# A second bank for the eighth expert's output, and the last layer's steps moved ahead of the scores

## The chip, the cores and the metric

The kernel runs on one core of one Trainium2 chip. The metric is the device time of one execution in microseconds, as the median over several runs. A profile is one execution of its own, with its own time.

## The reference

For each of 8 batches of 256 tokens with 128 features (`x`) and 64 context rows, four layers follow each other, each with a layer norm in front and a residual behind:

```
x = x + cross_attention_0(layernorm(x), ctx)        # 16 heads of 8; key padding and per-query masks
x = x + experts(layernorm(x))                       # 8 experts, 128 -> 512 -> 128, all of them computed
x = x + cross_attention_1(layernorm(x), ctx)        # 16 heads of 8; one mask
x = x + channel_mix(layernorm(x))

experts:      sum over e of  g_e * (relu(x W1_e + b1_e) W2_e + b2_e),   g = sigmoid(x Wg + bg) where over 0.5, else 0
channel_mix:  xr, xk = mixes of x and x one token earlier
              sigmoid(xr Wr) * (relu(xk Wk)^2 Wv)
```

## The kernel before

**Tiles.** Everything is kept transposed: 128 features on the partitions, the 256 tokens of a batch in the free dimension. `x` (all batches) and all weights stay in SBUF. The experts' products run in split precision: each of the two products is three matmuls (`hidden` L545 to L547, `expert_out` L557 to L559) of 128x128 by 128x256 in fp32r, a rounded part and a remainder. The relu is taken by ScalarE (`relu_first`, L803), the remainder by VectorE (`relu_second`, L1050). Norms, query, output and channel mix products are fp32 (two matmul instructions each in the trace).

**Turns.** `in_turns` (L99) writes eleven turns, here called turn 0 to turn 10: turn 0 holds only the first attention of batch 0; turn n (1 to 8) holds the experts of batch n-1 (`f`), and beside them the first attention of batch n (`a1`, up to turn 7), the second attention of batch n-2 (`a2`, from turn 2) and the channel mix of batch n-3 (`a3`, from turn 3); then come turn 9 (second attention of batch 7, channel mix of batch 6, no experts) and turn 10 (channel mix of batch 7). Turns 4 to 7 are a hardware loop.

**Positions.** A turn has 64 positions (`FFN`, L51). With experts each position is three matmuls: hidden steps of expert e+1 alternate with output steps of expert e, four each, and the output of expert 7 (positions 60 to 63) follows that of expert 6 (56 to 59) with no hidden step between. The steps of the other layers are hung on positions by tables (`FIRST`, `SECOND`, `LAST`, L57 to L61), and every engine walks through the same positions in the same order. So each engine's order is written out by hand, and an engine that waits holds all that stands behind it. The semaphores tie the engines together.

**Experts' output.** Expert e's output goes to `y_ps` (bank `expert_out`) for all eight. `expert_out` (L551) waits at its first product for `s_t`, the gating of expert e-1 out of the same bank. `gated_expert` (L1059) on VectorE multiplies by the gate and adds the bias (L1069); GpSimd adds experts 1 to 6 into `acc` (L1198); at expert 7 VectorE adds `acc` to `x` (L1066), gates expert 7 (L1069) and adds it (L1074), which raises `s_x2`. The second attention's mean product at position 2 of the next turn waits for `s_x2`.

**Attention.** Mean, variance (ScalarE: square, Ln, Exp), query product; the query is scaled and split in two parts (ScalarE L763, VectorE L992), and SP copies the parts in three transfers to the stacked operand (`stack_queries`, L341). The scores by query (L476) need these copies and give the row maxima (VectorE, L997), which are turned, copied by SP (`stack_max`), and used in the scores by key (L494), the exponentials (ScalarE, L775), the sums and values (L504, L509), the division (reciprocal L1009) and the projection (L515). Ahead of the first scores by query TensorE runs constant products whose result is not used (L464): 12 in each of the turns 1 to 8 (`IDLE_BY_QUERY`); in turns 0, 9 and 10 other constant products (L579) stand at several positions.

**Channel mix, the last layer.** Mean product, centring (VectorE L971), square (ScalarE L747), variance product, Ln and Exp (L752, L754), normalising (L980), two mixes (`mix_in`, L1080 and L1082), `mix_r` (L565) and the sigmoid's denominator (ScalarE L810, L812), `mix_k` (L570), relu (L816), square and reciprocal on VectorE (`mix_square`, L1087 and L1089), `mix_v` (L574), `mix_out` (L1094, L1096), and SP's store of the batch (L380). Its five products share one PSUM bank with the gate products of the experts (`wB_ps`): each waits for ScalarE's copy of the gate (L797), and the next gate product waits until the last layer's step has left the bank (`free_gate_bank`, L685).

Of the kernel before, what the change touches and what calls it, by code (L numbers as in the profile page):

```python
# [51 lines left out]
for _e in range(E):  # L52
# [8 lines left out]
LAST = dict(mean1=26, var1=29, scale1=34, mix_r=37, mix_k=42, mix_v=45)  # L61
# [27 lines left out]
def last_batch(b):  # L89

    return isinstance(b, int) and b == B - 1

# [66 lines left out]
def build(nc, ctx, a, out):  # L159
# [59 lines left out]
    y_ps, wB_ps = y_bank[:, 0:T], wB_bank[:, 0:T]  # L219
    rH = [sb(f"reluH{i}", [P, HC, T], F32R) for i in range(2)]  # L220
# [62 lines left out]
    def _(sp):  # L283
# [57 lines left out]
        def stack_queries(c, b):  # L341
            for part, h in ((0, 0), (2, 0), (1, 1)):
# [8 lines left out]
        def turn(f, a1, a2, a3):  # L351
            for at_pos in range(POSITIONS):
                if a1 is not None:
# [6 lines left out]
                    if at_pos == FIRST["query"] + 1:  # L360
                        stack_queries(at[0], a1)
# [9 lines left out]
                if a2 is not None:  # L371
                    if at_pos == SECOND["by_key"][3] + 2:
                        stack_next_keys(at[1], a2)
                    if at_pos == SECOND["query"] + 1:
                        stack_queries(at[1], a2)
# [11 lines left out]
    def _(pe):  # L387
# [163 lines left out]
        def expert_out(b, e, c):  # L551
# [5 lines left out]
            nc.tensor.matmul(y_ps, w2H[:, e, cols], rH[e % 2][:, c, :], start=c == 0, stop=False)  # L557
            nc.tensor.matmul(y_ps, w2H[:, e, cols], rL[e % 2][:, c, :], start=False, stop=False)  # L558
            mm = nc.tensor.matmul(y_ps, w2L[:, e, cols], rH[e % 2][:, c, :], start=False, stop=c == HC - 1)  # L559
# [25 lines left out]
        def turn(f, a1, a2, a3):  # L585
            idle = IDLE_AT_START if a1 is not None else IDLE_AFTER_EXPERTS if a2 is not None else IDLE_AT_END
            idle_bank = wB_bank if a1 is not None else hp[1]
            for at_pos in range(POSITIONS):
# [4 lines left out]
                if f is not None:  # L593
# [10 lines left out]
                    else:  # L604
# [4 lines left out]
                        expert_out(f, e, c)  # L609
# [21 lines left out]
                if a3 is not None:  # L631
                    last_layer(at_pos, a3, f)
# [58 lines left out]
        def last_layer(at_pos, b, f):  # L691
            spread = sum(1 for kind, e, c in FFN[:at_pos + 1] if (kind, c) == (OUT, 0))
            if f is not None and at_pos in [LAST[step] for step in left_gate_bank]:
                wait_past(pe, s_wB, E * f + spread)
            second_norm(at[1], ln[3], LAST, at_pos, b, wB_ps, wB_ps)
            if at_pos == LAST["mix_r"]:
# [3 lines left out]
            if at_pos == LAST["mix_k"]:  # L700
                mix_k(b)
# [580 lines left out]
```

## Time and profile before

| | |
|---|---|
| median of 3 runs | 454.47 us (454.47, 458.04, 454.47) |
| the profiled execution | 453.71 us, its span 451.8 us, 9126 instructions |
| TensorE matmul (PE) | 409.4 us busy, 91% of the span |
| TensorE weight load (PEld) | 363.1 us, 80% |
| VectorE (DVE) | 310.0 us, 69% |
| ScalarE (ACT) | 199.6 us, 44% |
| GpSimd (POOL) | 60.6 us, 13% |
| granted TensorE clock in 40 slices | third slice 8 tenths, all others 9 or more |

The page gives for one execution the busy time of each engine, the span in 40 slices, the DMA queues, the chain that ended last, and the costliest groups of instructions. Times are microseconds from the span's start. A row of the timeline gives the start, the duration, the engine, the line and the operation with `out<-in`, `xN` for N instructions merged, and in brackets the engine's idle time before it and what ended it. Matmuls are pipelined: a product of 0.28 us duration starts 0.12 us after the one before.

### The profile page before, as it was taken

What the parts mean: (1) busy time and instruction counts of PE and PEld (TensorE: products, weight loads), DVE (VectorE), ACT (ScalarE), POOL (GpSimd) and SP (SyncE); (2) the same over time, 40 slices, a digit from 0 to 9 for tenths busy, and PEclk for the clock granted to TensorE, in tenths of its full rate; (3) what the DMA queues carried; (4) which work ended last, traced back from release to release, by engine and by line L of the source; (5) the groups of instructions that cost most, each with busy time, mean ns of one, the idle gap of its engine ahead of it and who ended that gap; (6) DMA issues with size and microseconds to landing.
All of it is one profiled execution on the core that took longest, in us unless ns stands there. A gap on an engine that the chain in (4) does not pass through costs nothing.

```text
span 451.8 us, 9126 instructions
## 1 busy us (share of the span) xinstructions
PE 409.4 (91%) x3250; PEld 363.1 (80%) x3250; DVE 310.0 (69%) x609; ACT 199.6 (44%) x452; POOL 60.6 (13%) x92
## 2 busy tenths in 40 slices
PE   4888999989998899999989998999889989998875
PEld 2676898879888888898888978897889789877754
DVE  3643754767776689678967896688769885773454
ACT  2013636452654374536453645455445535442222
POOL 0000412330112011201020102001201120111000
PEclk9989999999999999999999999999999999999999
DMA  7784240205030503050215011500250022000100
GB/s 213 149 277 126 43 129 4 52 6 70 7 63 5 70 7 71 7 72 8 50 27 70 6 36 39 70 6 15 61 69 6 7 59 37 4 20 14 25 13 12
DMA packets 25546, 22.87 MB, mean 51 GB/s; under 512 B 10736, under 2 KB 24112, under 8 KB 25008
## 3 DMA queue, kind: packets, MB, share of 16 engines
q1 hardware_dynamic: 24080, 16.84, 20.7%
q10 hardware_dynamic: 1440, 5.68, 3.7%
q8 instruction: 17, 0.28, 0.3%
q14 instruction: 9, 0.07, 0.1%
HBM read 8.25 MB, written 2.10 MB: 23 GB/s over the span
## 4 chain that ended last, share of the span: by engine, by line
PE 64%; DMA 12%; ACT 8%; DVE 8%; SPq 4%; issue 3%; POOL 0%; ACTq 0%; DVEq 0%
DMA att_q_stack<-att_q_split 9%; PE expert_out L557 5%; PE hidden L545 5%; PE expert_out L559 5%; PE expert_out L558 5%; PE hidden L547 4%; PE hidden L546 4%; PE att_scores L476 3%; PE att_misc L504 3%; SPq L345 3%; PE att_scores L509 3%; PE att_misc L476 3%; PE att_misc L445 2%; DMA att_q_stack<-att_negmax_T 2%; PE att_scores L494 2%
## 5 line engine op out<-in xcount | busy, mean ns | idle before, releaser
L803 ACT ACTIVATE reluH<-hidden 128x512 fp32r<-128x512 f32 x128 | 75.4, 594 | 101.1 <-PE hidden L547 99.5
L1050 DVE SCALAR_TENSOR_TENSOR reluL<-hidden,reluH 128x512 fp32r<-128x512 f32 x128 | 87.2, 686 | 33.8 <-ACT reluH L803 33.2
L545 PE MATMUL hidden<-ffn_xnH,w1H 128*128 128x256 f32 (+1 forms) x256 | 86.3, 337 | 0.4 <-DVE ffn_xnL L1025 0.4
L557 PE MATMUL expert_out<-reluH,w2H 128*128 128x256 f32 x256 | 78.4, 306 | 8.1 <-DVE rows L1069 8.1
L1198 POOL TENSOR_TENSOR experts_sum<-experts_sum,rows 128x256 f32<-128x256 f32 x48 | 35.3, 734 | 288.3 <-DVE rows L1069 288.3
L559 PE MATMUL expert_out<-reluH,w2L 128*128 128x256 f32 x256 | 72.0, 281 | 0.0
L558 PE MATMUL expert_out<-reluL,w2H 128*128 128x256 f32 x256 | 72.0, 281 | 0.0
L547 PE MATMUL hidden<-ffn_xnH,w1L 128*128 128x256 f32 (+1 forms) x256 | 71.9, 281 | 0.0
L546 PE MATMUL hidden<-ffn_xnL,w1H 128*128 128x256 f32 (+1 forms) x256 | 71.9, 281 | 0.0
L557 PEld LDWEIGHTS expert_out<-reluH,w2H 128*128 128x128 f32 x256 | 48.5, 189 | 10.2 <-issue 9.5
L545 PEld LDWEIGHTS hidden<-ffn_xnH,w1H 128*128 128x128 f32 x256 | 48.5, 190 | 3.1 <-issue 0.5
L546 PEld LDWEIGHTS hidden<-ffn_xnL,w1H 128*128 128x128 f32 x256 | 48.5, 190 | 1.5
L558 PEld LDWEIGHTS expert_out<-reluL,w2H 128*128 128x128 f32 x256 | 48.4, 189 | 0.7
L559 PEld LDWEIGHTS expert_out<-reluH,w2L 128*128 128x128 f32 x256 | 48.3, 189 | 0.0
L547 PEld LDWEIGHTS hidden<-ffn_xnH,w1L 128*128 128x128 f32 x256 | 48.2, 188 | 0.0
L997 DVE TENSOR_REDUCE att_negmax<-att_scores 128x8 f32<-128x512 f32 x32 | 22.0, 689 | 29.4 <-PE att_scores L476 29.4
L1069 DVE SCALAR_TENSOR_TENSOR rows<-expert_out,columns,rows 128x256 f32<-128x256 f32 x56 | 27.0, 482 | 15.0 <-PE expert_out L559 13.1
L797 ACT COPY rows<-gate_rows_ps 128x256 f32<-128x256 f32 x64 | 23.7, 370 | 21.6 <-PE gate_rows_ps L536 21.6
L1009 DVE RECIPROCAL att_recip<-att_misc 128x256 f32<-128x256 f32 x16 | 28.0, 1747 | 4.9 <-PE att_misc L504 4.8
L476 PE MATMUL att_scores<-att_k_stack,att_q_stack 112*128 112x128 f32 x128 | 18.9, 269 | 9.2 <-DMA att_q_stack<-att_q_split 8.9
L476 PEld LDWEIGHTS att_scores<-att_k_stack,att_q_stack 112*128 112x128 f32 x128 | 16.9, 191 | 11.0 <-issue 6.2
L775 ACT ACTIVATE att_exp<-att_misc 128x512 f32<-128x512 f32 x32 | 19.0, 593 | 8.2 <-PE att_misc L494 8.2
(152 smaller groups left out, 728.9 us busy)
## 6 DMA issues: line engine op xcount, KB each, us to landing
att_q_stack<-att_q_split SPq DMA_DIRECT2D x48, 128.0 KB, 4.3
att_q_stack<-mask_rows SPq DMA_DIRECT2D x10, 512.0 KB, 4.9
att_exp<-w_dram ACTq DMA_DIRECT2D x3, 1024.0 KB, 5.9
att_k_stack<-k_parts SPq DMA_DIRECT2D x90, 16.0 KB
weights_staged<-w_dram ACTq DMA_DIRECT2D x1, 1024.0 KB, 11.0
outT_dram<-x SPq DMA_DIRECT2D x8, 128.0 KB, 4.2
x<-xT_dram ACTq DMA_DIRECT2D x1, 896.0 KB, 5.3
rows<-ctxT_dram SPq DMA_DIRECT2D x2, 256.0 KB, 4.2
```

The lines of the kernel that those rows point to most:

```text
L476: mm = nc.tensor.matmul(c.scores[u % 2][:, P * k:P * (k + 1)], c.R[0:ROW_MAX, p, P * j:P * (j + 1)], c.K[0:ROW_MAX, p, :], start=True, sto ...
L545: nc.tensor.matmul(o, w1H[:, e, cols], row(xnH, b % 2), start=True, stop=False)
L546: nc.tensor.matmul(o, w1H[:, e, cols], row(xnL, b % 2), start=False, stop=False)
L547: mm = nc.tensor.matmul(o, w1L[:, e, cols], row(xnH, b % 2), start=False, stop=True)
L557: nc.tensor.matmul(y_ps, w2H[:, e, cols], rH[e % 2][:, c, :], start=c == 0, stop=False)
L558: nc.tensor.matmul(y_ps, w2H[:, e, cols], rL[e % 2][:, c, :], start=False, stop=False)
L559: mm = nc.tensor.matmul(y_ps, w2L[:, e, cols], rH[e % 2][:, c, :], start=False, stop=c == HC - 1)
L803: nc.scalar.activation(rH[e % 2][:, c:c + 2, :].rearrange("p k c -> p (k c)"), hp[c // 2][:, :], ACT.Relu).then_inc(s_rH, 1)
L1009: nc.vector.reciprocal(c.rec[:, :], c.misc).then_inc(c.s_rec, 1)
L1050: nc.vector.scalar_tensor_tensor(rL[e % 2][:, c:c + 2, :].rearrange("p k c -> p (k c)"), hp[c // 2][:, :], 0.0, rH[e % 2][:, c:c + 2, :].r ...
L1069: nc.vector.scalar_tensor_tensor(yt if e else acc[:, :], y_ps, b2[:, e:e + 1], wB[e % 2], ALU.add, ALU.mult).then_inc(s_t, 1)
L1198: nc.gpsimd.tensor_tensor(acc[:, :], acc[:, :], yt, ALU.add).then_inc(s_acc, 1)
```

## The change

Three edits. The eighth expert's output goes to the first attention's score bank, free at that time, and its wait for the seventh gating goes; in return the first scores by query wait for the gatings of the batch before, and the eighth output for the mask rows of the next batch, which use the same bank. The last layer's steps get new positions, others in turn 9 than elsewhere; where no experts run, ScalarE issues one of the three query copies from its own queue, and in turn 10 ScalarE squares the relu. `IDLE_BY_QUERY` goes from 12 to 6, and the constant products of turn 9 are set anew.

```
-LAST = dict(mean1=26, var1=29, scale1=34, mix_r=37, mix_k=42, mix_v=45)
+LAST = dict(mean1=9, var1=12, scale1=14, mix_r=17, mix_k=29, mix_v=33)
+LAST_BESIDE = dict(mean1=15, var1=17, scale1=19, mix_r=25, mix_k=33, mix_v=35)
...
-IDLE_AFTER_EXPERTS = {SECOND["mean0"]: 3, SECOND["var0"]: 1, SECOND["by_query"][0]: 28,
-                      SECOND["by_query"][2]: 1, SECOND["by_query"][3]: 1, SECOND["turn_max"]: 4, SECOND["turn_max"] + 1: 7,
+IDLE_AFTER_EXPERTS = {SECOND["mean0"]: 3, SECOND["var0"]: 1, LAST_BESIDE["mean1"]: 4, LAST_BESIDE["var1"]: 3,
+                      SECOND["by_query"][0]: 16, SECOND["by_query"][2]: 1, SECOND["by_query"][3]: 1,
+                      SECOND["turn_max"]: 4, LAST_BESIDE["mix_k"]: 2, LAST_BESIDE["mix_v"]: 3, SECOND["by_key"][0]: 4,
                       SECOND["by_key"][2]: 1, SECOND["by_key"][3]: 1, SECOND["values"]: 2, SECOND["project"]: 4}
-IDLE_BY_QUERY = 12
+IDLE_BY_QUERY = 6
...
+def last_places(f, a2):
+    return LAST_BESIDE if f is None and a2 is not None else LAST
...
+    last_y_ps = at[0].sc[:, 0:T]
...
-        def stack_queries(c, b):
-            for part, h in ((0, 0), (2, 0), (1, 1)):
+        def stack_queries(c, b, alone):
+            for part, h in ((0, 0), (1, 1)) if alone else ((0, 0), (2, 0), (1, 1)):
...
-                if a3 is not None and at_pos == LAST["mix_v"] + 3:
+                if a3 is not None and at_pos == last_places(f, a2)["mix_v"] + 3:
                     sp.wait_ge(s_x4, a3 + 1)
...
                 wait_past(pe, c.s_ctx, b)
+                if c.layer == 0:
+                    wait_past(pe, s_t, E * (b - 1))
...
-            if c == 0:
+            if c == 0 and e < E - 1:
                 wait_past(pe, s_t, E * b + e)
+            if c == 0 and e == E - 1 and masked is not None:
+                pe.wait_ge(s_mf, masked + 1)
+            y = last_y_ps if e == E - 1 else y_ps
...
             nc.scalar.copy(c.qs[:, 0, :], c.q[:, :]).then_inc(c.s_qH, 1)
+            if alone:
+                act.wait_ge(c.s_qH, b + 1)
+                act.dma_start(c.R[2 * PF:3 * PF, :, :].bitcast(F32), c.qs[:, 0, :].bitcast(F32)).then_inc(c.s_R_q, 16)
...
+        def mix_square(b):                                  # ScalarE, in turn 10 alone
+            act.wait_ge(s_kr, b + 1)
+            nc.scalar.activation(kr, kr, ACT.Square).then_inc(s_ka, 1)
...
-        def mix_square(b):                                  # VectorE
-            dve.wait_ge(s_kr, b + 1)
-            nc.vector.tensor_tensor(kr, kr, kr, ALU.mult).then_inc(s_ka, 1)
+        def mix_square(b, at_end):
+            if not at_end:
+                dve.wait_ge(s_kr, b + 1)
+                nc.vector.tensor_tensor(kr, kr, kr, ALU.mult).then_inc(s_ka, 1)
             dve.wait_ge(s_rl, b + 1)
             nc.vector.reciprocal(rr, rr).then_inc(s_rr, 1)
```

`alone` is true where a turn has no experts (turns 0 and 9). VectorE's gating reads `last_y_ps` for expert 7. Every place that used `LAST` uses the table of its turn.

## Rows read from the trace of the kernel before

**Rows 1.** Waits of TensorE, whole span: us in total, times, longest.

```profile
PE att_scores L476 <- DMA att_q_stack<-att_q_split: 8.9, 9, 2.1
PE expert_out L557 <- DVE rows L1069: 8.1, 8, 1.2
...
PE gate_rows_ps L574 <- DVE rows L1087: 2.0, 4, 1.1
```

**Rows 2.** Timeline of TensorE, end of turn 5 and start of turn 6.

```profile
275.08 0.28 PE L536 MATMUL gate_rows_ps<-gate_T,sel 128*128 x1
276.51 0.35 PE L557 MATMUL expert_out<-reluH,w2H 128*128 128x256 f32 x1 [1.15 <-DVE rows L1069]
...
279.56 0.69 PE L445 MATMUL att_misc<-x,centre_w 128*128 x2
```

**Rows 3.** Timeline of VectorE over the same stretch.

```profile
277.32 0.56 DVE L1066 TENSOR_TENSOR x<-x,experts_sum 128x256 f32 x1 [0.95 <-POOL experts_sum L1198]
278.21 0.49 DVE L1069 SCALAR_TENSOR_TENSOR rows<-expert_out,columns,rows 128x256 f32<-128x256 f32 x1 [0.33 <-PE expert_out L559]
278.81 0.51 DVE L1074 TENSOR_TENSOR x<-x,rows 128x256 f32 x1
```

**Rows 4.** Timeline of TensorE, query stage of turn 6.

```profile
288.46 1.60 PE L464 MATMUL att_scores<-sel 128*128 128x256 f32 x12
290.92 0.66 PE L476 MATMUL att_scores<-att_k_stack,att_q_stack 112*128 112x128 f32 x4 [0.87 <-DMA att_q_stack<-att_q_split]
...
296.89 0.60 PE L445 MATMUL gate_rows_ps<-x,mean_w 128*128 x2
...
297.45 0.28 PE L558 MATMUL expert_out<-reluL,w2H 128*128 128x256 f32 x1
```

**Rows 5.** Timeline of ScalarE in turn 6: gate copy, square, relu, Ln.

```profile
285.09 0.37 ACT L797 COPY rows<-gate_rows_ps 128x256 f32<-128x256 f32 x1
...
298.11 0.42 ACT L747 ACTIVATE ln_rows<-ln_centred 128x256 f32<-128x256 f32 x1 [0.66 <-DVE ln_centred L971]
299.49 0.60 ACT L803 ACTIVATE reluH<-hidden 128x512 fp32r<-128x512 f32 x1 [0.96 <-PE hidden L547]
299.99 0.47 ACT L752 ACTIVATE ln_rows<-gate_rows_ps,eps 128x256 f32<-128x256 f32 x1
```

**Rows 6.** Timeline of VectorE in turn 6: centring, normalising, end of the first mix.

```profile
297.66 0.42 DVE L971 TENSOR_TENSOR ln_centred<-x,gate_rows_ps 128x256 f32<-128x256 f32 x1
...
302.03 0.42 DVE L980 TENSOR_TENSOR mix_xn<-ln_centred,ln_rows 128x256 f32<-128x256 f32 x1
...
302.87 0.48 DVE L1082 SCALAR_TENSOR_TENSOR mix_r_k<-mix_xn,columns,rows 128x256 f32<-128x256 f32 x1
```

**Rows 7.** Timeline of turn 9, several engines; SPq is SP's DMA queue.

```profile
414.26 6.41 PE L579 MATMUL hidden<-w_all,centre_w 128*128 128x128 f32 x56
415.94 1.89 SPq L345 DMA_DIRECT2D att_q_stack<-att_q_split  x3
...
431.64 0.59 ACT L775 ACTIVATE att_exp<-att_misc 128x512 f32<-128x512 f32 x1
434.17 1.07 PE L504 MATMUL att_misc<-att_exp,ident_v_mask 128*32 128x256 f32 x16
435.60 1.75 DVE L1009 RECIPROCAL att_recip<-att_misc 128x256 f32<-128x256 f32 x1
```

**Rows 8.** Timeline of turn 10, three engines.

```profile
445.10 0.42 ACT L812 ACTIVATE rows<-rows 128x256 f32<-128x256 f32 x1
446.75 1.75 DVE L1089 RECIPROCAL rows<-rows 128x256 f32<-128x256 f32 x1
446.89 0.70 PE L574 MATMUL gate_rows_ps<-rows,w_all 128*128 128x256 f32 x2 [0.34 <-DVE rows L1087]
...
448.60 0.42 DVE L1094 TENSOR_TENSOR rows<-rows,gate_rows_ps 128x256 f32<-128x256 f32 x1
```

**Rows 9.** Busy time by stretch: PE, PEld, DVE, ACT, POOL (x), PEclk, DMA share, GB/s; turn 0.

```profile
25.50:29.00 3.50, 3.50 (x14) 2.56 (x13) 1.01 (x3) 0.40 (x1) 0.00 (x0) 0.51 0.58 224
```

More of the change, by code:

```diff
@@ L549, in hidden, with expert_out @@
                 mm.then_inc(s_h, 1)
[L551 removed]
+        def expert_out(b, e, c, masked):
             if c % 2 == 0:
                 pe.wait_ge(s_rL, 2 * E * b + (2 * e + c // 2 + 1))
[L554 removed]
+            if c == 0 and e < E - 1:
                 wait_past(pe, s_t, E * b + e)
+            if c == 0 and e == E - 1 and masked is not None:
+                pe.wait_ge(s_mf, masked + 1)
+            y = last_y_ps if e == E - 1 else y_ps
             cols = slice(P * c, P * (c + 1))
[L557 to L559 removed]
+            nc.tensor.matmul(y, w2H[:, e, cols], rH[e % 2][:, c, :], start=c == 0, stop=False)
+            nc.tensor.matmul(y, w2H[:, e, cols], rL[e % 2][:, c, :], start=False, stop=False)
+            mm = nc.tensor.matmul(y, w2L[:, e, cols], rH[e % 2][:, c, :], start=False, stop=c == HC - 1)
             if c == HC - 1:
@@ L608, in turn @@
                             spread_gate(f, e)
-                        expert_out(f, e, c)
+                        expert_out(f, e, c, a1 + 1 if a1 is not None and not last_batch(a1) else None)
                     if at_pos == TURN_GATES:
@@ L689, in free_gate_bank, with last_layer @@
                 pe.wait_ge(left_gate_bank[max(since)[1]], b + 1)
-        def last_layer(at_pos, b, f):
+        def last_layer(at_pos, b, f, times):
             spread = sum(1 for kind, e, c in FFN[:at_pos + 1] if (kind, c) == (OUT, 0))
-            if f is not None and at_pos in [LAST[step] for step in left_gate_bank]:
+            if f is not None and at_pos in [times[step] for step in left_gate_bank]:
                 wait_past(pe, s_wB, E * f + spread)
-            second_norm(at[1], ln[3], LAST, at_pos, b, wB_ps, wB_ps)
-            if at_pos == LAST["mix_r"]:
+            second_norm(at[1], ln[3], times, at_pos, b, wB_ps, wB_ps)
+            if at_pos == times["mix_r"]:
                 if isinstance(b, int) and b == 0:
@@ L699, in last_layer @@
                 mix_r(b)
-            if at_pos == LAST["mix_k"]:
+            if at_pos == times["mix_k"]:
                 mix_k(b)
-            if at_pos == LAST["mix_v"]:
+            if at_pos == times["mix_v"]:
                 mix_v(b)
@@ L758, in keep_query_weights, with split_query @@
             nc.scalar.copy(W[f"L{l}_q"][:, :], wB_bank[:, 0:P]).then_inc(s_wq, 1)
-        def split_query(c, b):
+        def split_query(c, b, alone):
             act.wait_ge(c.s_q, b + 1)
@@ L816, in mix_relu, with attention @@
             nc.scalar.activation(kr, wB_ps, ACT.Relu).then_inc(s_kr, 1)
-        def attention(c, n, times, at_pos, b):
+        def mix_square(b):
+            act.wait_ge(s_kr, b + 1)
+            nc.scalar.activation(kr, kr, ACT.Square).then_inc(s_ka, 1)
+        def attention(c, n, times, at_pos, b, alone):
             if at_pos == times["mean0"] + 1:
@@ L823, in attention @@
             if at_pos == times["query"] + 1:
-                split_query(c, b)
+                split_query(c, b, alone)
             if at_pos == times["turn_max"] + 1:
@@ L864, in turn @@
                 if a2 is not None:
-                    attention(at[1], ln[2], SECOND, at_pos, a2)
+                    attention(at[1], ln[2], SECOND, at_pos, a2, f is None)
                 if a3 is not None:
-                    if at_pos == LAST["mean1"] + 1:
+                    last = last_places(f, a2)
+                    if at_pos == last["mean1"] + 1:
                         square(ln[3], a3, None)
-                    if at_pos == LAST["var1"] + 1:
+                    if at_pos == last["var1"] + 1:
                         inverse_root(ln[3], a3, wB_ps)
-                    if at_pos == LAST["mix_r"] + 1:
+                    if at_pos == last["mix_r"] + 1:
                         mix_sigmoid(a3)
-                    if at_pos == LAST["mix_k"] + 1:
+                    if at_pos == last["mix_k"] + 1:
                         mix_relu(a3)
+                        if f is None and a2 is None:
+                            mix_square(a3)
         in_turns(act, turn)
@@ L1068, in gated_expert @@
             dve.wait_ge(s_wB, E * b + (e + 1))
-            nc.vector.scalar_tensor_tensor(yt if e else acc[:, :], y_ps, b2[:, e:e + 1], wB[e % 2],
+            nc.vector.scalar_tensor_tensor(yt if e else acc[:, :], last_y_ps if e == E - 1 else y_ps, b2[:, e:e + 1], wB[e % 2],
                                            ALU.add, ALU.mult).then_inc(s_t, 1)
@@ L1161, in turn @@
                 if a3 is not None:
-                    second_norm(ln[3], LAST, at_pos, a3, wB_ps)
-                    if at_pos == LAST["scale1"]:
+                    last = last_places(f, a2)
+                    second_norm(ln[3], last, at_pos, a3, wB_ps)
+                    if at_pos == last["scale1"]:
                         mix_in(a3)
-                    if at_pos == LAST["mix_k"] + 1:
-                        mix_square(a3)
-                    if at_pos == LAST["mix_v"] + 1:
+                    if at_pos == last["mix_k"] + 1:
+                        mix_square(a3, f is None and a2 is None)
+                    if at_pos == last["mix_v"] + 1:
                         mix_out(a3)
```

8 lines of the change are left out of this document (4 added, 4 removed).

## The prediction

> **What bounds the kernel now.** I read the page's engine shares first (TensorE 91% busy, VectorE 69%, in the table above), then TensorE's waits, then one middle turn on every engine, then the last two turns. The middle turns repeat to 0.01 us and take 46.5 us each, nearly all of it TensorE's products at 0.12 us from start to start. So there a change is worth what it takes out of TensorE's own queue, and only if nothing else ends later. The waits name two places [rows 1]: 8.1 us, eight times, for VectorE's gating (L1069) ahead of an expert's first product, and 8.9 us, nine times, for the copies of the split queries. In the last two turns nothing fills TensorE, and the chain of single steps sets the end.
>
> **The eighth output's bank.** Step 7's output follows step 6's with no hidden step between. TensorE issues the gate product at 275.08, and its next product only at 276.51 [rows 2]; with 0.12 for the gate product, 1.31 us are lost per turn, 10.5 us in eight turns. The new bank removes that wait. What is late next: position 2 of the following turn needs `s_x2`, the finished sum. That sum goes over GpSimd, which the change leaves alone: VectorE adds the accumulated experts at 277.32, just after GpSimd (0.95 us waited for it), to 277.88; then gates step 7 at 278.21, then adds it from 278.81 to 279.32 [rows 3]. Without the wait for TensorE (0.33 us) the gating can start at 277.88 or a little before, the last add 0.6 later, and `s_x2` comes at about 278.95 where it was 279.32. TensorE began the mean product at 279.56 [rows 2], held by its own queue. Freed of 1.31 it would be there at 278.25 and now waits for `s_x2` until about 279.0. **Of 1.31 us some 0.55 is kept**, so 8 x 0.55 = 4.4 us (ends: 0, if the sum does not move, and 10.5). The two added waits cost nothing: the mask rows (`s_mf`) are made some fourteen positions before position 60, and the new wait ahead of the first scores asks for gatings of a turn ago. Nobody queues behind either.
>
> **The last layer moved to positions 9 to 33, six turns (3 to 8).** Before, the query copies land at 290.92, and TensorE spends 2.46 us from 288.46 on twelve constant products (1.60) and a wait (0.87) [rows 4]. Three moved products, at 0.44 each (296.89 to 297.45 with one ordinary product of 0.12 in it [rows 4]), would fill 1.3 of it. But they are a chain over ScalarE and VectorE, and TensorE is in order. The mean product needs the gate bank, which ScalarE's copy leaves at 285.46 [rows 5]; product done about 286.2, centring 0.42 [rows 6], square 0.42 [rows 5] to 287.1, variance product at 287.2 to 287.9; ScalarE first takes one hidden relu (0.60, from about 288.2, when the products behind the variance are done), then Ln (0.47 [rows 5]) and Exp, put at as much: about 289.65. Normalising and the first mix take from 302.03 to 303.35, 1.32 us [rows 6]: `mix_r` can start about 291.05, while TensorE's own queue would bring it there at 288.46 - 0.36 + 2 x 0.44 = 289.0. Behind it stand one product (0.44), three of the expert (0.36) and six constant ones (0.80): scores by query at 292.65. Compared with 290.92 plus the 1.32 of moved work, that is **0.4 later**. So the six constant products that go are worth nothing in these turns: a wait of 2.05 for `mix_r` stands in their place. Against it, the third product's wait for the squared keys at the crowded end of the turn goes (rows 1: 2.0 us in four turns, 1.1 of them in turn 9); I take 0.3 a turn. Net +0.1, six turns: **+0.6**. The ends are -1.65 a turn (no wait at `mix_r`, scores at the landing) and +2.6 (below). Next to be late are the copies of the row maxima: between positions 26 and 32 two products leave and one comes, so TensorE is at the scores by key 0.44 earlier, and a wait of up to that lies inside the ends. The output's store moves with it on SP, from position 48 to 36, ahead of the next keys and the mask; those are wanted a turn later, so the wait for `s_x4` holds nobody. GpSimd's queue is not touched.
>
> **Turn 1** has twelve constant products and no wait behind them (nine waits for ten query stages [rows 1]); six fewer give between 0 and 0.8, I take 0.15, since the copies land about then.
>
> **Queries copied from two queues (turns 0 and 9).** SP takes 1.89 us for three issues, 0.63 each [rows 7]. With one on ScalarE's queue the last lands 0.63 earlier. In turn 0 TensorE waits for it (2.1, the longest [rows 1]): **-0.65** (ends: 0, if the busy transfers bind, and -2.1). In turn 9 the sixteen constant products come after the variance product and run, at 6.41/28 = 0.23 each [rows 7], 3.7 us, to about when the old landing was; I take -0.2.
>
> **Turn 9.** Now all of the last layer of batch 6 lies ahead of the scores by key. Before, the sums of the softmax (L504) wait until 434.17, behind the last layer's third product, though the last exponential ends at 432.23 (431.64 + 0.59) [rows 7]. They can start at 432.25: 1.9 less. The division started at 435.60 because VectorE was busy with the last layer, while the sums ended at 435.24 (434.17 + 1.07) [rows 7]: 0.4 less. With 0.2 from the queries: **-2.5** (ends -1.5 and -3.2).
>
> **Turn 10.** The square goes from VectorE to ScalarE, so the reciprocal of 1.75 us (446.75) no longer waits for it; it needs only the sigmoid's denominator, ready at 445.52 (445.10 + 0.42), and ends about 447.3. The third product, 446.89 to 447.59, then sets the last multiplication, before at 448.60 [rows 8]: **-1.0** (ends 0 and -1.2). The Trainium skill (ScalarE: Activation LUTs, Rules for kernel authors) advises VectorE for multiplications; by it the square should stay, and this 1.0 would be lost. The square takes 0.42 on ScalarE [rows 5], so what counts is the queue it leaves.
>
> **Sum.** -4.4 + 0.6 - 0.15 - 0.65 - 2.5 - 1.0 = -8.1 us against the profiled execution's 453.71 (span 451.8): 445.6. The median of the runs shown, 454.47, stands 0.76 above that execution, so the forecast is **446.4 us**.
>
> **Rivals.**
> - *The last layer fits into the gap* (chance 0.17). ScalarE and VectorE reach its steps early enough that TensorE hardly waits at position 17. For it: TensorE waits there for a copy and for no engine [rows 4], so ScalarE and VectorE had time left. Against it: the chain above has eight steps, each behind the last on another engine. At two thirds of the lower end, -1.2 a turn instead of +0.1: 446.4 - 6 x 1.3 = 438.6.
> - *The in-order queue pays more for the early last layer* (0.12 at half strength, 0.07 in full). Every step at positions 9 to 17 that comes late holds both layers' scores, because the second layer's query steps queue behind the centring and the square. From +1.35 a turn it eats the whole gain (8.1/6), from about 2.1 the kernel is over 1% slower. Half strength gives about 454; in full, +2.6 a turn, 446.4 + 6 x 2.6 = 462.0: slower. Against it: the first layer's queries are issued at position 8, ahead of all of it.
> - *The clock falls* (0.04). After turn 0's wait of 2.1 us [rows 1] the granted clock was 0.51 for 3.5 us of full work (the lower level, 1.2 GHz) [rows 9], some 1.7 us lost. Six constant products fewer leave TensorE idle longer in turns 2 to 8; one such fall in each: 446.4 + 7 x 1.7 = 458.3. Against it: the waits of 0.87 there [rows 4] were passed at full clock, by the page's slices (table above). The Trainium skill (TensorE: Matmul & The Clock Gate, HAM oscillation) describes such falls after waits for DMA; by that rule this rival is how the shorter filling would be paid.
>
> **How the numbers follow.** The forecast has 0.60 (its own range 442.5 to 450), the rivals 0.17, 0.12, 0.07 and 0.04. The range 438.5 to 452 holds the forecast, most of the first rival and part of the half-strength case: 0.80. About 1%, 4.5 us, is what a measurement can tell from no change. Faster by more: 0.60 + 0.17 = 0.77; within: 0.12 and 0.03 of the clock, 0.15; slower: 0.07 and 0.01, 0.08.
>
> **What would show it.** No wait ahead of L557 for L1069, and in its place one of about 0.7 us for `s_x2` (L1074) at the mean product: right; no such wait means that more than 0.55 is kept. A wait for the first mix (L1082) ahead of `mix_r` in the middle turns: right; a wait for the query copies instead: the first rival. Middle turns of about 46.0 us. In turn 9 the sums start on the last exponential, in turn 10 the last multiplication on TensorE's product. What would make it wrong: a middle turn that isn't within 1 us of 46.0.

## The result and the profile after

The changed kernel takes 451.26 us (median of 20 runs, 448.66 to 455.01) against 454.94 for the kernel before (20 runs); the ratio is 0.9917, 95% interval 0.9892 to 0.9943. It is faster by about 3.7 us; the forecast was 8.1. The ratios here and below leave out runs that took more than 1.5% longer than the fastest of their kernel. The profiled execution took 449.65 us, with a span of 447.9 (before 453.71 and 451.8).

TensorE's waits, whole span (us in total, times, longest), to hold against [rows 1]:

```profile
PE att_misc L453 <- DVE x L1097: 6.4, 8, 1.0
PE gate_rows_ps L578 <- DVE mix_r_k L1105: 5.3, 7, 0.8
PE att_scores L486 <- DMA att_q_stack<-att_q_split: 5.1, 3, 3.1
...
PE gate_rows_ps L546 <- ACT ln_rows L765: 2.1, 6, 0.3
...
PE gate_rows_ps L453 <- ACT rows L813: 1.2, 4, 0.3
```

The wait of 8.1 us for the gating is gone. In its place stand a wait for the finished sum (first row) and one for the first mix at `mix_r` (second row). The waits for the query copies have left the middle turns; one of 3.1 us stands in turn 0 and one of 1.6 in turn 2. The last two rows are waits at the gate bank that were not there before.

The turn's end, on VectorE, GpSimd and TensorE (start, duration), to hold against [rows 2, 3]:

```profile
323.27 0.74 POOL L1223 TENSOR_TENSOR experts_sum<-experts_sum,rows 128x256 f32<-128x256 f32 x1 [3.74 <-DVE rows L1092]
324.15 0.55 DVE L1089 TENSOR_TENSOR x<-x,experts_sum 128x256 f32 x1 [0.96 <-POOL experts_sum L1223]
324.63 0.47 DVE L1092 SCALAR_TENSOR_TENSOR rows<-att_scores,columns,rows 128x256 f32<-128x256 f32 x1
325.20 0.52 DVE L1097 TENSOR_TENSOR x<-x,rows 128x256 f32 x1
...
326.01 0.69 PE L453 MATMUL att_misc<-x,centre_w 128*128 x2 [0.90 <-DVE x L1097]
```

From VectorE's first add to the last one it was 1.49 us (277.32 to 278.81), now it is 1.05: 0.44 less. The product comes 0.29 after the sum is done (325.72 to 326.01).

In the kernel before, the last product of TensorE ahead of this one stands at

```profile
279.39 0.28 PE L547 MATMUL hidden<-ffn_xnH,w1L 128*128 x1
```

At 0.12 us from start to start the mean product was due at 279.51, and it came at 279.56 [rows 2]. So TensorE's queue and the finished sum arrived together there, and from the last add's start to the mean product it was 0.75 us before (278.81 to 279.56) and is 0.81 now (325.20 to 326.01). The turn's end could gain only what the sum itself gained.

The same turn 7 up to the scores by query, on TensorE:

```profile
332.05 0.69 PE L453 MATMUL gate_rows_ps<-x,mean_w 128*128 x2 [0.29 <-ACT rows L813]
...
333.94 0.67 PE L457 MATMUL gate_rows_ps<-ln_rows,mean_w 128*128 128x256 f32 x2
...
336.01 0.38 PE L546 MATMUL gate_rows_ps<-gate_T,sel 128*128 x1 [0.35 <-ACT ln_rows L765]
...
337.92 0.67 PE L578 MATMUL gate_rows_ps<-mix_r_k,w_all 128*128 128x256 f32 x2 [0.82 <-DVE mix_r_k L1105]
...
338.78 0.87 PE L474 MATMUL att_scores<-sel 128*128 128x256 f32 x6
339.50 0.56 PE L486 MATMUL att_scores<-att_k_stack,att_q_stack 112*128 112x128 f32 x4
```

The steps between these products, on VectorE and ScalarE:

```profile
332.93 0.42 DVE L994 TENSOR_TENSOR ln_centred<-x,gate_rows_ps 128x256 f32<-128x256 f32 x1 [0.30 <-PE gate_rows_ps L453]
...
335.00 0.60 ACT L819 ACTIVATE reluH<-hidden 128x512 fp32r<-128x512 f32 x1 [0.74 <-PE hidden L557]
335.49 0.47 ACT L765 ACTIVATE ln_rows<-gate_rows_ps,eps 128x256 f32<-128x256 f32 x1
...
336.44 0.43 DVE L1003 TENSOR_TENSOR mix_xn<-ln_centred,ln_rows 128x256 f32<-128x256 f32 x1
```

The scores start 13.49 us behind the turn's mean product (326.01); before it was 11.36 (279.56 to 290.92, [rows 2, 4]). Of the 2.13, 1.32 are the three moved products; 0.8 are lost.

Each experiment below is read from one table. It has the start of the last add (`s_x2`) of turn 1, then the differences from one such start to the next, and what follows the last one to the end of the span; all in us, from one profiled execution of each kernel.

| kernel | turns 0, 1 | turn 2 | turn 3 | turns 4 to 7, mean | turn 8 | turns 9, 10 |
|---|---|---|---|---|---|---|
| before | 95.14 | 44.21 | 46.45 | 46.49 | 39.07 | 41.04 |
| changed | 95.46 | 43.76 | 46.06 | 46.65 | 38.16 | 37.83 |
| e1 | 95.91 | 43.78 | 45.97 | 46.04 | 38.68 | 41.04 |
| e2 | 94.86 | 43.77 | 45.79 | 46.05 | 38.71 | 37.79 |
| e3 | 95.19 | 43.80 | 45.38 | 45.96 | 37.43 | 37.84 |
| e4 | 95.93 | 45.35 | 46.06 | 46.64 | 38.18 | 37.79 |
| e5 | 96.83 | 43.80 | 47.06 | 47.24 | 37.33 | 37.83 |
| e6 | 94.70 | 45.34 | 46.08 | 46.65 | 38.15 | 37.83 |
| e7 | 95.80 | 43.02 | 45.31 | 46.17 | 37.66 | 37.83 |
| e8 | 96.11 | 43.81 | 46.05 | 46.65 | 38.16 | 38.87 |
| e9 | 97.23 | 43.80 | 45.34 | 45.48 | 37.98 | 37.81 |
| e10 | 93.78 | 43.03 | 44.82 | 45.23 (turn 4: 46.09, then 44.94) | 37.52 | 37.83 |
| e11 | 94.35 | 42.99 | 44.59 | 45.47 | 36.95 | 37.81 |

Before against changed: the middle turns are 0.16 longer where 0.45 less was forecast, turns 0 and 1 are 0.3 longer where 1.35 less was forecast (0.8 and one boundary), turn 8 and the ends gained.

### The profile page after: what moved, and what is told of

Same layout as the page of the kernel before. It is cut to its first block, busy times and chain, and to the rows that moved or that the text cites. A ratio compares the mean times of both kernels' runs of the same rounds, so it can differ in the third digit from the quotient of the medians.

```text
span 447.9 us, 9037 instructions
## 1 busy us (share of the span) xinstructions
PE 404.6 (90%) x3196; PEld 356.1 (80%) x3196; DVE 310.4 (69%) x608; ACT 201.4 (45%) x453; POOL 61.5 (14%) x92
## 3 DMA queue, kind: packets, MB, share of 16 engines
q10 hardware_dynamic: 1728, 5.94, 4.1%
## 4 chain that ended last, share of the span: by engine, by line
issue 39%; PE 33%; DVE 8%; ACT 6%; POOL 6%; DMA 6%; SPq 2%; POOLq 1%; DVEq 0%; ACTq 0%
POOL experts_sum L1223 4%; DMA att_q_stack<-att_q_split 3%; PE hidden L555 2%; PE hidden L557 2%; PE hidden L556 2%; PE expert_out L570 2%; PE att_misc L514 2%; PE expert_out L571 2%; PE expert_out L572 2%; POOL att_v_stack L1215 2%; PE att_scores L486 2%; ACT reluH L819 1%; DMA att_q_stack<-att_negmax_T 1%; PE hidden L592 1%; PE att_scores L519 1%
## 5 line engine op out<-in xcount | busy, mean ns | idle before, releaser
L555 PE MATMUL hidden<-ffn_xnH,w1H 128*128 128x256 f32 (+1 forms) x256 | 85.2, 333 | 0.4 <-DVE ffn_xnL L1048 0.4
L570 PE MATMUL expert_out<-reluH,w2H 128*128 128x256 f32 x224 | 70.4, 314 | 0.0
L571 PE MATMUL expert_out<-reluL,w2H 128*128 128x256 f32 x224 | 63.0, 281 | 0.0
L572 PE MATMUL expert_out<-reluH,w2L 128*128 128x256 f32 x224 | 62.9, 281 | 0.0
L570 PEld LDWEIGHTS expert_out<-reluH,w2H 128*128 128x128 f32 x224 | 42.5, 190 | 1.0
L571 PEld LDWEIGHTS expert_out<-reluL,w2H 128*128 128x128 f32 x224 | 42.4, 189 | 0.8
L572 PEld LDWEIGHTS expert_out<-reluH,w2L 128*128 128x128 f32 x224 | 42.3, 189 | 0.0
L1092 DVE SCALAR_TENSOR_TENSOR rows<-expert_out,columns,rows 128x256 f32<-128x256 f32 x48 | 23.1, 481 | 15.4 <-PE expert_out L572 14.5
L453 PE MATMUL att_misc<-x,centre_w 128*128 128x256 f32 (+1 forms) x48 | 15.7, 409 | 11.4 <-DVE x L1097 6.4
L791 ACT ACTIVATE att_exp<-att_scores 128x512 f32<-128x512 f32 x32 | 19.4, 605 | 11.3 <-PE att_scores L504 10.9
```

The source lines that it names most:

```text
L555: nc.tensor.matmul(o, w1H[:, e, cols], row(xnH, b % 2), start=True, stop=False)
L570: nc.tensor.matmul(y, w2H[:, e, cols], rH[e % 2][:, c, :], start=c == 0, stop=False)
L571: nc.tensor.matmul(y, w2H[:, e, cols], rL[e % 2][:, c, :], start=False, stop=False)
L572: mm = nc.tensor.matmul(y, w2L[:, e, cols], rH[e % 2][:, c, :], start=False, stop=c == HC - 1)
L791: nc.scalar.activation(c.E[:, 2 * v:2 * v + 2, :].rearrange("p k c -> p (k c)"), c.scores[v % 2], ACT.Exp).then_inc(c.s_E, 1)
```

## The experiments

Ratios are to the kernel before, run beside each, with their 95% interval.

**e1: the bank alone, on the kernel before.**

```
+    last_y_ps = at[0].sc[:, 0:T]          # before's LAST, 12 constant products, before's ends
+            if c == 0 and e < E - 1: wait_past(pe, s_t, E * b + e)
+            y = last_y_ps if e == E - 1 else y_ps
```

> The kernel before with the first edit alone: the eighth expert's output in the first attention's score bank, the last layer's places and the 12 constant products as before. Theory A (the boundary gains by itself, the finished sum over GpSimd binds next): a middle turn falls from 46.47 us to about 46.0, by about 0.45 in each of eight turns, -3.6 us in all, ratio to the kernel before about 0.992, as good as the whole change (0.9917). Rival B (the bank gains nothing by itself, since the time goes back at the scores by query, whose copies then have to be waited for longer): a middle turn stays within 0.1 of 46.47, ratio 1.000.

Measured: 451.54 us, ratio 0.9915 (0.989 to 0.994); middle turns 46.04. Theory A: the first edit alone gives what the whole change gives. The other edits cost as much in the middle turns as they give at the ends.

**e2: the last layer back at its old places.**

```
-LAST = dict(mean1=9, var1=12, scale1=14, mix_r=17, mix_k=29, mix_v=33)
+LAST = dict(mean1=26, var1=29, scale1=34, mix_r=37, mix_k=42, mix_v=45)   # in the turns with experts
-IDLE_BY_QUERY = 6
+IDLE_BY_QUERY = 12
```

> The changed kernel with the last layer back at its old places (26 to 45) in the turns with experts, and 12 constant products; the end turns and turn 0 stay as changed. Theory A (the early last layer costs 0.6 us a turn in turns 3 to 7, gains some 0.4 in turn 8): middle turns of 46.0 instead of 46.64, about -2.7 us against the changed kernel, ratio to the kernel before about 0.986. Rival B (the early places are no loss, and the middle turns' gain went elsewhere, to the bank's new waits or the end of the turn): middle turns stay at 46.6, ratio 0.992.

Measured: 447.89 us, ratio 0.9837 (0.9809 to 0.9864); middle turns 46.05, turn 8 0.55 longer than in the changed kernel. Theory A. Against e2 the early places cost 0.27 in turn 3 and 0.60 in each of turns 4 to 7 and give 0.55 back in turn 8: +2.1 us in all. The constant products do not explain it: turn 2, which has no last layer, is the same with 6 constant products (43.76) as with 12 (43.77).

**e3: no constant products.**

```
-IDLE_BY_QUERY = 6
+IDLE_BY_QUERY = 0
```

> The changed kernel with no constant products ahead of the first layer's scores by query in turns 1 to 8 (six before). Theory A (the copies of the queries have long landed when TensorE comes, so the six products, 0.72 us a turn, lie on the path): middle turns of 45.9 to 46.0 instead of 46.64, -4 to -5.5 us in all, ratio to the kernel before 0.980 to 0.983. Rival B (a wait for the copies or for the finished sum of the experts takes their place): middle turns above 46.4, ratio about 0.992. Rival C (TensorE idles and its granted clock falls in the turns): granted clock under 0.98 over the span, and slower than the changed kernel.

Measured: 446.57 us, ratio 0.9818 (0.9781 to 0.9855). Theory A: 0.69 of the 0.72 us a turn come back. In turn 7 the products stand so:

```profile
322.98 0.69 PE L453 MATMUL att_misc<-x,centre_w 128*128 x2 [0.85 <-DVE x L1097]
...
334.92 0.67 PE L578 MATMUL gate_rows_ps<-mix_r_k,w_all 128*128 128x256 f32 x2 [0.81 <-DVE mix_r_k L1105]
...
335.78 0.56 PE L486 MATMUL att_scores<-att_k_stack,att_q_stack 112*128 112x128 f32 x4
```

The scores come 12.80 behind the mean product without a wait for the copies. So in the changed kernel nothing needed filling there; the chain to `mix_r` had already passed the landing.

**e4: turn 0's query copies all on SP's queue.**

```
-                        stack_queries(at[0], a1, f is None)
+                        stack_queries(at[0], a1, False)
```

> The changed kernel with the three query copies of turn 0 all on SP's queue again (turn 9 keeps its two queues). Theory A (the transfers of the start fill the DMA engines, so the landing hardly depends on who issues): the first scores by query start within 0.3 us of the 22.1 of the changed kernel, TensorE waits there about 3 us again, and the two falls of the granted clock in turn 0 stay: ratio to the changed kernel 0.999 to 1.001. Rival B (the issue on a second queue is worth its 0.63 us): scores at 22.7, 0.6 us slower. Rival C (the second queue's transfer is what shifted the idle time, and so the second fall of the clock, which costs 1.5 us): one fall only, and 1 to 1.5 us faster than the changed kernel.

Measured: 449.99 us, ratio 0.9888 (0.9845 to 0.9932), not distinguishable from the changed kernel's 0.9917. The first scores started at 22.86, outside theory A's 0.3 and near B's 22.7; B's 0.6 us do not show in the time. Over the kernels in which the landing ends the wait they start at 22.69, 22.74 and 22.86 with one queue (before, e1, e4) and at 22.12, 22.43, 22.50, 22.30, 22.32, 22.95 and 22.71 with two (changed, e2, e3, e5, e7, e8, e9): 0.29 earlier in the mean, with a spread of 0.8 among the latter, so a gain is likely but not shown. Rival C fell: in this execution the clock was low once in turn 0, for longer, and once more in turn 2 (45.35 instead of 43.8).

**e5: the last layer's steps set wider apart.**

```
-LAST = dict(mean1=9, var1=12, scale1=14, mix_r=17, mix_k=29, mix_v=33)
+LAST = dict(mean1=9, var1=17, scale1=19, mix_r=25, mix_k=33, mix_v=41)    # in the turns with experts
-IDLE_BY_QUERY = 6
+IDLE_BY_QUERY = 0
```

> The changed kernel with the last layer's steps in the turns with experts set wider apart (positions 9, 17, 19, 25, 33, 41 for 9, 12, 14, 17, 29, 33) and no constant products there (6 before). Theory A (what cost the gain is the chain of short steps crowded into positions 9 to 17: waits of 0.29, 0.35 and 0.81 us a turn): no wait of TensorE for mix_r_k at mix_r, the two norm products fill the gap ahead of the query copies' landing, and a middle turn is that of the old places less these two products of 0.44, 46.03 - 0.88 = 45.15; ratio to the kernel before about 0.973. Rival B (the places hardly matter, the constants do): middle turns as in the run without constants, 45.95, ratio 0.981. Rival C (the crowded end of the turn returns, wait for the squared keys at the third product): 45.6 or more.

Measured: 456.19 us, ratio 0.9992 (0.9953 to 1.0031); middle turns 47.24. All three theories missed: C's "45.6 or more" covers the number, but TensorE does not wait for the squared keys. The profiled execution took 453.57 us; seven of the twelve runs took 456 or more, at a granted clock of 0.985 or less. The wait at `mix_r` is gone, as A said, but a new one stands at the turning of the row maxima. VectorE and TensorE in turn 7:

```profile
343.21 0.68 DVE L1021 TENSOR_REDUCE att_negmax<-att_misc 128x8 f32<-128x512 f32 x1
343.81 0.58 DVE L1004 TENSOR_TENSOR mix_xn<-ln_centred,ln_rows 128x256 f32<-128x256 f32 x1
...
345.73 0.48 DVE L1106 SCALAR_TENSOR_TENSOR mix_r_k<-mix_xn,columns,rows 128x256 f32<-128x256 f32 x1
346.33 0.69 DVE L1021 TENSOR_REDUCE att_negmax<-att_scores 128x8 f32<-128x512 f32 x1
...
348.75 0.40 PE L494 MATMUL att_misc<-ident_v_mask,att_negmax_split 128*32 128x128 f32 x2 [0.89 <-DVE att_negmax_split L1029]
```

Position 19 put the normalising and both mixes, 2.4 us of VectorE (343.81 to 346.21), between the second and the third row maximum. VectorE takes its steps in the written order, so the third maximum and TensorE behind it had to wait for them.

**e6: 24 constant products for 12 in turn 0.**

```
-IDLE_AT_START = {FIRST["by_query"][0]: 12, ...
+IDLE_AT_START = {FIRST["by_query"][0]: 24, ...
```

> The changed kernel with 24 constant products for 12 ahead of the first scores by query of turn 0. Theory A (the fall of the granted clock in turn 0 follows TensorE's wait of some 3 us there): the wait shrinks to under 0.7 us, the first fall goes, granted clock over the span 0.996 or more, and 1.5 us or more is gained: ratio to the changed kernel 0.997 or lower. Rival B (the falls are not bound to that wait): a fall of 3 us or more still stands between 24 and 31 us and the time is that of the changed kernel. Rival C (12 more products last longer than the wait): up to 0.5 us slower.

Measured: 451.18 us, ratio 0.9911 (0.9876 to 0.9946). In the profiled execution theory A held for turn 0: no wait, no fall. But a fall came in turn 2, behind a wait for copies of 1.60 us, and cost 1.6 us (45.34 instead of 43.76); over the runs the kernel is no faster. Busy time by stretch of this kernel (length, then PE, PEld, DVE, ACT, POOL, granted clock, DMA share, GB/s), and below it that wait:

```profile
24.00:28.00 4.00, 3.72 (x26) 3.14 (x27) 2.53 (x7) 0.62 (x2) 0.00 (x0) 1.00 0.67 223
34.00:38.00 4.00, 3.51 (x43) 2.58 (x44) 0.94 (x1) 1.68 (x4) 0.00 (x0) 1.00 0.07 14
...
108.00:112.00 4.00, 4.00 (x27) 4.00 (x26) 2.36 (x5) 0.60 (x1) 0.73 (x1) 0.68 0.02 2
```

```profile
106.64 0.66 PE L486 MATMUL att_scores<-att_k_stack,att_q_stack 112*128 112x128 f32 x4 [1.60 <-DMA att_q_stack<-att_q_split]
```

In the changed kernel the first two of these stretches were at 0.57:

```profile
24.00:28.00 4.00, 4.00 (x16) 2.89 (x16) 1.87 (x5) 0.00 (x0) 0.00 (x0) 0.57 0.73 217
34.00:38.00 4.00, 4.00 (x34) 2.57 (x37) 0.39 (x1) 1.35 (x3) 0.00 (x0) 0.57 0.03 7
```

**e7: VectorE adds the seventh expert.**

```
+            if e == E - 2:                       # GpSimd adds experts 1 to 5 only
+                nc.vector.tensor_tensor(row(x, b), row(x, b), acc[:, :], ALU.add).then_inc(s_xa, 1)
...
+            if e == E - 2:
+                nc.vector.tensor_tensor(row(x, b), row(x, b), yt, ALU.add).then_inc(s_xa, 1)
```

> The changed kernel with the seventh expert (e = 6) added to x by VectorE: GpSimd adds experts 1 to 5 only, VectorE adds that sum to x ahead of the seventh gating. Theory A (after the bank's change the chain of the finished sum over GpSimd binds the turn's end, 0.74 us and two hand-overs): VectorE's chain of five steps of about 0.5 us ends some 0.4 earlier, TensorE's wait at the first norm's product falls from 1.0 to about 0.5 or 0.6, middle turns 46.2 instead of 46.64, ratio to the kernel before about 0.985. Rival B (VectorE itself binds there, so its added step costs what GpSimd's hand-over gave): middle turns 46.6 or more, ratio 0.992.

Measured: 446.76 us, ratio 0.9838 (0.9787 to 0.9888); middle turns 46.17, 0.48 less. Theory A. The waits for the sum went from 6.4 us in eight turns to:

```profile
PE att_misc L453 <- DVE x L1103: 2.8, 6, 0.6
```

VectorE's add takes 0.43 us where GpSimd's took 0.74, and one hand-over goes. So behind the new bank GpSimd's chain did set the turn's end.

**e8: the two edits of the end turns undone.** Turn 9's copies on SP's queue, turn 10's square on VectorE.

```
-                    attention(at[1], ln[2], SECOND, at_pos, a2, f is None)
+                    attention(at[1], ln[2], SECOND, at_pos, a2, False)
-                        mix_square(a3, f is None and a2 is None)
+                        mix_square(a3, False)
```

> The changed kernel with two undone edits that the trace tells apart: in turn 9 all three query copies on SP's queue, in turn 10 the square on VectorE. Theory A (in turn 9 the sixteen constant products set the scores, in turn 10 VectorE's queue set the end): in turn 9 the scores by query start 10.1 us behind the first norm's product as in the changed kernel, and turn 10 takes 1.0 us longer, from the last layer's mean product to the last multiplication 9.4 instead of 8.33; the ends together 38.9 us instead of 37.86. Rival B (the second queue's 0.6 us counts in turn 9): scores at 10.7, the ends 39.5. Rival C (the place of the square is worth nothing): turn 10 at 8.4.

Measured: 451.98 us, ratio 0.9934 (0.9904 to 0.9965); the ends 38.87, theory A's 38.9. In turn 9 the scores start at 421.31, 10.12 behind the mean product (411.19); in the changed kernel it is 10.13 (410.52 to 420.65). The second queue is worth nothing there. The transfers show the same: in the changed kernel the last of the three copies is issued 5.29 behind the mean product, in the kernel before 5.94, and in both it lands 9.99 behind it (issue to landing 4.70 us instead of 4.05). So the earlier issue brought no earlier landing; what sets the landing is not shown. In turn 10 the reciprocal waits behind the square again, and all of the 1.0 us is in that order (VectorE and TensorE):

```profile
444.15 0.42 DVE L1109 TENSOR_TENSOR rows<-rows 128x256 f32<-128x256 f32 x1 [1.60 <-ACT rows L832]
444.49 1.75 DVE L1111 RECIPROCAL rows<-rows 128x256 f32<-128x256 f32 x1
444.63 0.70 PE L587 MATMUL gate_rows_ps<-rows,w_all 128*128 128x256 f32 x2 [0.34 <-DVE rows L1109]
446.34 0.42 DVE L1116 TENSOR_TENSOR rows<-rows,gate_rows_ps 128x256 f32<-128x256 f32 x1
```

**e9: only the norm's two products ahead of the scores; in turn 9 ten constant products for sixteen.**

```
+LAST = dict(mean1=9, var1=17, scale1=34, mix_r=37, mix_k=42, mix_v=45)    # in the turns with experts
-IDLE_BY_QUERY = 6
+IDLE_BY_QUERY = 0
-                      SECOND["by_query"][0]: 16, ...
+                      SECOND["by_query"][0]: 10, ...
```

> The changed kernel with, in the turns with experts, only the last layer's two norm products ahead of the scores by query (positions 9 and 17), its normalising and everything behind at the old places (34, 37, 42, 45), and no constant products; in turn 9 ten constant products instead of sixteen ahead of the first scores by query. Theory A (the run with the places set wider apart lost because VectorE's normalising and two mixes, 2.4 us, stood between the row maxima; the norm products themselves fit into the gap): no wait of TensorE for VectorE's split maxima at their turning, middle turns 46.03 - 0.88 = 45.15 us, ratio to the kernel before about 0.972. Rival B (any step of the last layer ahead of the scores costs its time again): middle turns 46.0 or more. In turn 9, theory A (the sixteen constant products set the scores there): six fewer bring the scores from 10.1 us behind the norm's product to between 8.7 and 9.5. Rival B (the copies' landing sets them): 10.1 again, with a wait for the copies.

Measured: 445.96 us, ratio 0.9787 (0.9736 to 0.9839); middle turns 45.48, between the theories. No wait for the row maxima: what e5 lost was VectorE's mixes. TensorE waits 0.49 for the copies, and the scores start at 334.89, again 11.36 behind the mean product (323.53), exactly as before the change: 11.36 is the landing. Of the 0.88 of products moved into that gap 0.57 are gained; where the other 0.3 goes, behind the scores, was not followed up. In turn 9 rival B:

```profile
416.85 0.63 PE L487 MATMUL att_scores<-att_k_stack,att_q_stack 112*128 112x128 f32 x4 [1.27 <-DMA att_q_stack<-att_q_split]
```

That is 10.1 behind the mean product (406.74) with a wait for the copies of 1.27: there the landing sets the scores, and the sixteen constant products only fill the time up to it. The kernel before, with one queue, waited for the copies as well (0.74) and started at the same 10.12 (411.29 to 421.41).

**e10, e11 and e12: gains together.** All three add the seventh expert on VectorE and have 24, 8 and 18 constant products in turns 0, 1 and 2. e10 and e12 have e9's places, with none and four constant products in the later turns; e11 has the changed kernel's places and none.

```
+  {0: 0, 1: 8, 2: 18}.get(b, IDLE_BY_QUERY) if isinstance(b, int) else IDLE_BY_QUERY
```

> The kernel of e9 (sixteen constant products in turn 9) with the seventh expert added by VectorE, 24 constant products in turn 0, 8 in turn 1 and 18 in turn 2, none later. Theory A (gains of separate waits add up): middle turns 45.15 - 0.4 = 44.75, ratio to the kernel before 0.963. Rival B (one wait takes the other's place): middle turns as in e9.

> The changed kernel, last layer at its new places, with the seventh expert added by VectorE and constant products in turns 0 (24), 1 (8) and 2 (18) alone. Theory A (gains add up): middle turns 45.95 - 0.42 = 45.53, and with the long waits of turns 0 and 2 filled the granted clock stays at 0.996 or more in most runs; ratio to the kernel before 0.970. Rival B (clock falls stay): 0.975 with a clock of 0.992 or less.

> The kernel of e10 with four constant products instead of none ahead of the first layer's scores by query from turn 3 on. Theory A (the copies' landing sets those scores, so four products of 0.12 us fill the wait of 0.48 and cost nothing, and TensorE's clock falls in fewer runs): middle turns 44.95 as in e10, ratio to the kernel before 0.965. Rival B (the four products lie on the path): middle turns 45.4. Rival C (the clock's falls in e10 come from other places): the runs' times spread as in e10, over 6 us.

Measured: e10 443.35 us, ratio 0.9733 (0.9675 to 0.9792); e11 441.26 us, 0.9678 (0.9631 to 0.9725); e12 440.20 us, 0.9661 (0.962 to 0.9703). The turns add up as theory A says: 44.94 for turns 5 to 7 in e10 (45.48 less 0.54), 45.47 in e11 (45.96 less 0.49), 44.93 for turns 5 to 7 in e12, its four products free. But e10, whose middle turns are half a microsecond shorter than e11's, has the longer median of the two, though the intervals of six runs each overlap: its runs spread from 439.74 us (granted clock 0.998 over the span) to 446.68 (0.985), e11's from 440.37 to 442.22 at 0.996 or 1.0. In the turns, e10 waits for the copies and e11 does not. Four constant products in that wait (e12) bring most of the runs to 439.3 to 441.1. The range of e12 still has one run of 446.63; so theory A holds for its turns and only mostly for the clock. **e11 and e12 beat both kernels:** by their ratios they take some 2.5% less than the changed kernel.

## Why the forecast came out too low

The spans of the two profiled executions differ by 4.0 us where the forecast had 8.1. The parts, as forecast and as measured, each from one execution of each kernel:

| part | forecast | measured | from |
|---|---|---|---|
| eighth output's bank, eight turns | -4.4 | -3.5 | e1: -3.07 in turns 2 to 8, one more turn at their mean |
| early last layer, turns 3 to 8 | +0.6 | +2.1 | changed against e2 |
| turns 0 and 1, without the bank | -0.8 | +0.8 | table: +0.3, with turn 1's boundary of 0.45 taken out |
| turns 9 and 10 | -3.5 | -3.2 | table |
| sum | -8.1 | -3.8 | |

The 0.2 missing from the sum is turn 3, where e2 is 0.18 shorter than e1; why is open. All four terms came out worse than forecast. Two are off by some 1.5 us each, the early last layer and turns 0 and 1; only the first of these is the change's own doing, the second is mostly chance.

- **The bank.** The mechanism is as forecast, and the wait for `s_x2` stands where it was named. The term was too large: 0.55 a turn for 0.44. The prediction took TensorE to be held by its own queue in the kernel before; the product at 279.39 shows that the sum was due at the same time, so all that could be gained is by how much the sum came earlier, 0.44. The working let TensorE start 0.05 behind the finished sum, though [rows 2, 3] already had 0.24 between them; in the trace after it is 0.29.
- **The early last layer: the step that failed.** It came out 0.5 a turn higher than the +0.1 of the forecast in turns 4 to 7, and 0.4 of that is the chain to `mix_r`, put 0.4 late at the scores and measured 0.8 late. From `mix_r` to the scores it took 1.58 (337.92 to 339.50) where 1.60 was forecast, so the loss lies ahead of it. The forecast added up the durations and left out what lies between them. From the end of the norm's product to the centring it is 0.19 (332.74 to 332.93), and by the variance product the chain is 0.29 behind: 7.93 after the mean product (333.94) where 7.64 was forecast. The hidden products stand behind it on TensorE, ScalarE's relu behind those and the Ln behind the relu; `mix_r` comes at 11.91 where 11.49 was forecast. The waits of 0.29 and 0.35 at the gate bank lie inside this chain. The last 0.1 is the crowded end of the turn: from the scores to the projection 0.2 came back where 0.3 was forecast. That the six constant products that went are worth nothing was right. The six that were left stood in the forecast's own sum with 0.80 behind `mix_r`, so on the path; that they could go too, for 0.69 a turn (e3), does not follow in it.
- **Turn 0: the sign was wrong.** The second queue brought the first scores 0.57 forward in the profiled pair and 0.29 in the means over ten kernels, not 0.65. The Trainium skill (Trainium Kernel Development and Optimization, Key Constraints) says that issuing from several queues saves the issue time alone, on the same DMA engines; the trace agrees: in turn 0 the DMA share stood over 1.0 up to the scores (1.06 in the changed kernel from 20 to 22 us), and in turn 9 even the earlier issue was worth nothing (e8). What made turn 0 longer in the profiled execution was the clock. From the first scores to the projection e6 takes 17.46 us with no fall, before 17.58 with one (22.69 to 40.27), the changed kernel 18.99 with two (22.12 to 41.11). But e1, whose turn 0 is that of the kernel before, takes 18.66. So these 1.4 us are mostly luck, how the clock fell in one execution, and not the change. Against e6 the one fall in the profiled execution of before cost only a small part of the 1.7 us that the forecast gave to a fall.
- **The ends.** Turn 10 came as forecast: 8.33 us from the mean product to the last multiplication where it was 9.39 [rows 8], and e8 shows that the square's place is the cause. By the rule for multiplications that the prediction cited from the Trainium skill (ScalarE: Activation LUTs, Rules for kernel authors), this microsecond would be lost; here the measurement decides against it. In turn 9 the sums start 21.02 behind the mean product where it was 22.88: the forecast 1.9; the queries gave 0 of their 0.2, as the last copy landed no earlier (e8).
- **The rivals.** The first, a last layer that fits, fell for the places of this change; e9 shows that its norm alone nearly fits. The second came true at under half of its half strength (+0.6 a turn instead of +1.35). The third, the clock, was put in the wrong place: not in each of the turns 2 to 8, but in turn 0, and in turn 2 of some executions (e4, e6), where the wait for copies grew from 0.85 to 1.6 with six constant products fewer.
- **The sign to look for was too loose.** "Within 1 us of 46.0" let 46.65 pass, though the whole forecast for these turns was 0.45.

What stays open: why in an execution the clock falls behind one wait of 1.6 us and not behind another. The changed kernel's profiled execution passed the wait of 1.61 in turn 2 at full clock; e4 and e6 did not.

## What to carry to other kernels

A chain of short steps over three engines that is moved into a gap on one engine is worth the gap only if every engine that it crosses is free there: list the neighbours in VectorE's and ScalarE's queues as well as in TensorE's, and move first the steps that need the fewest of them (here the norm's two products, not the mixes). Once one wait of a chain is gone, price the next link with its hand-over; here GpSimd's add was worth as much again as the bank. When filling work stands ahead of a wait, check in the trace after whether there still is a wait behind it: if not, the filling is on the path.

## What the runs showed of the hardware

Of two kernels that do the same work, the one with middle turns 0.5 us shorter had the longer median (e10 and e11; the intervals overlap), with a granted clock of 0.987 or less in three of its six runs. The Trainium skill (TensorE: Matmul & The Clock Gate, HAM oscillation) describes such falls behind waits for DMA; the trace agrees in e6, where the fall left turn 0 with its wait and came in turn 2 behind another. How long a fall lasts varies: in turn 0 of the changed kernel each of the two falls spans at most the 4 us of its stretch above, at 0.57. The profiled execution of e12 was its longest run (446.63 us), and its extra time is one fall in turn 4, behind a wait of 1.48 us: over 10 us of full work at the lower level (same columns as above):

```profile
194.00:198.00 4.00, 2.52 (x13) 2.43 (x12) 1.18 (x2) 0.23 (x1) 0.01 (x1) 0.71 0.47 45
198.00:202.00 4.00, 4.00 (x20) 4.00 (x20) 2.18 (x4) 0.60 (x1) 0.72 (x1) 0.50 0.00 0
202.00:206.00 4.00, 4.00 (x21) 4.00 (x20) 2.89 (x6) 0.97 (x2) 0.00 (x0) 0.50 0.00 0
206.00:210.00 4.00, 4.00 (x23) 3.89 (x23) 1.59 (x3) 0.37 (x2) 0.73 (x1) 0.59 0.03 8
```

That turn took 52.65 us; in e10 the same turn, with a wait of 1.65 at the same place and no fall, took 46.09.
